# Two cross layers on eight cores: five PSUM banks in one tensor, loads in 256 KB pieces released per product, eight whole groups in place of ten, and new orders

## The chip, the cores and the metric

The kernel runs on the 8 cores of one Trainium2 chip. Each core computes 64 of the 512 batch rows with no exchange between the cores. The metric is the device time in microseconds of the slowest core.

The engines are named as in the profile: PE is TensorE, DVE is VectorE, ACT is ScalarE, POOL is GpSimd, SP is SyncE, which issues most loads. Each works through its own queue in order, and waits on semaphores that other engines raise.

## The reference

```python
x0 = transpose(x, (0, 2, 1))                        # (512, E=32, F=64)
z1 = relu(einsum('ofh,bef,beh->boe', W1, x0, x0) + b1)      # W1: 128 x 64 x 64
direct1, nxt = z1[:, :64, :], z1[:, 64:, :]
hidden1 = transpose(nxt, (0, 2, 1))
z2 = relu(einsum('ofh,bef,beh->boe', W2, x0, hidden1) + b2) # W2: 64 x 64 x 64
y = sum(concatenate([direct1, z2], axis=1), axis=-1)        # (512, 128)
```

For every pair of batch row and embedding index the 64 fields are multiplied pairwise, and a matrix sums the products: layer 1 multiplies x with itself (a symmetric matrix of products, so W1's two triangles are added first), layer 2 multiplies x with the second half of layer 1's output.

## The kernel before

A core has 64 rows x 32 embedding indices = 2048 columns, in four tiles of 512. For each tile the products of layer 1 come in eight groups of 128 x 1024 (numbers 0 to 7), each two terms of the contraction of 128 rows. A product is V times R: V holds the 64 fields twice and, in a second copy, shifted by 32 partitions; R holds the fields turned by a different offset for each of eight numbers n (group n uses R's n-th row block). Layer 2 has four groups "direct" of 1024 (GpSimd, from Hd, the hidden rows) and six groups "turned" of 2048 (VectorE, from Hp, the hidden rows shifted by 32, 64 or 96 partitions).

A group of layer 1 is done in one of two ways:

- **whole**: VectorE writes the product in fp32, and PE multiplies it in fp32 (two matmul records for each of the two terms, line 919).
- **split**: VectorE writes the product, ScalarE rounds it to a high part (line 497), GpSimd subtracts (line 804, the low part), and PE does three rounded matmuls for each term: high with W1's high and low part (line 928), low with W1's high part (line 937).

Ten of the 32 groups are whole, six of tile 0 and four of tile 1. For tile 0, R and V are not loaded: x is loaded once (`x_rows`), split into a high and a low part, and PE writes R's blocks 1 to 7 and V by multiplying with a 0/1 matrix ("selection", lines 858 and 866); ScalarE copies R out of PSUM (line 443). W1 is loaded as pairs in nine pieces into the ring `zp`; each piece is summed (line 631), rounded (line 489) and subtracted (line 638) before split groups can use it; whole groups need only the sum. R of tiles 1 to 3, V, W2 and W1 are loaded by SP.

The order on each engine is a table written out in the file: PE_ORDER, DVE_ORDER, ACT_ORDER, POOL_ORDER. A table PACE says which product must be made before SP issues a load. PSUM has `Vp` (2 banks), `Hp` (3 banks), one bank of acc1 and two of acc2. In tile 0, R's blocks pass through Hp's three banks in turn: a selection matmul waits until the copy three places before it is done. The copy of V for the next tile goes into Vp, so it waits for the last product of the present tile.

PE begins with 11 matmuls on zeros (lines 845 to 849) while x is on its way.

Of the kernel before, what the change touches and what calls it, by code (L numbers as in the profile page):

```python
# [32 lines left out]
F = 64  # L33
# [7 lines left out]
NT = 8  # L41
# [19 lines left out]
PACE = {  # L61
    ('w1', 6): ('whole', 0, 0),
    ('w1', 7): ('whole', 0, 1),
    ('w1', 8): ('whole', 0, 3),
    ('v', 1): ('whole', 0, 3),
    ('r', 1, 0): ('whole', 0, 2),
    ('r', 1, 1): ('split', 0, 6),
    ('r', 1, 2): ('split', 0, 5),
    ('r', 1, 3): ('whole', 0, 7),
    ('r', 1, 4): ('whole', 0, 4),  # L70
    ('w2', 1): ('whole', 0, 4),
    ('w2', 0): ('split', 1, 4),
    ('v', 2): ('split', 1, 5),
    ('r', 2, 0): ('split', 1, 5),
    ('r', 2, 1): ('whole', 1, 0),
    ('r', 2, 2): ('turned', 0, 5),
}
# [12 lines left out]
    ("repeat h", 0, 3), ("low", 1, 4), ("repeat h", 0, 1), ("squares", 1, 0), ("whole", 1, 7), ("whole", 1, 0),  # L90
    ("turned", 0, 5), ("direct", 0, 3), ("turned", 0, 2), ("turned", 0, 6), ("direct", 0, 0), ("direct", 0, 1),
    ("direct", 0, 2), ("high", 1, 5), ("high", 1, 6), ("low", 1, 5), ("low", 1, 6), ("turned", 0, 3), ("high", 2, 2),
    ("high", 2, 3), ("low", 2, 2), ("low", 2, 3), ("high", 2, 1), ("high", 2, 4), ("squares", 2, 0), ("high", 2, 7),
    ("low", 2, 1), ("low", 2, 4), ("low", 2, 7), ("turned", 0, 7), ("turned", 0, 4), ("direct", 1, 1),
    ("direct", 1, 3), ("turned", 1, 4), ("turned", 1, 3), ("direct", 1, 0), ("turned", 1, 6), ("turned", 1, 2),
    ("high", 2, 5), ("high", 2, 0), ("high", 2, 6), ("low", 2, 5), ("low", 2, 0), ("low", 2, 6), ("turned", 1, 5),
    ("direct", 1, 2), ("high", 3, 2), ("high", 3, 5), ("high", 3, 4), ("high", 3, 7), ("low", 3, 2), ("high", 3, 3),
    ("squares", 3, 0), ("low", 3, 5), ("low", 3, 4), ("low", 3, 7), ("turned", 1, 7), ("direct", 2, 1),
    ("turned", 2, 4), ("turned", 2, 2), ("turned", 2, 6), ("low", 3, 3), ("high", 3, 6), ("high", 3, 0),
    ("high", 3, 1), ("low", 3, 6), ("low", 3, 0), ("low", 3, 1), ("turned", 2, 7), ("turned", 2, 3), ("turned", 2, 5),  # L100
    ("direct", 2, 2), ("direct", 2, 0), ("direct", 2, 3), ("turned", 3, 5), ("direct", 3, 2), ("turned", 3, 4),
    ("turned", 3, 2), ("direct", 3, 1), ("direct", 3, 3), ("turned", 3, 7), ("turned", 3, 6), ("direct", 3, 0),
    ("turned", 3, 3),
# [5 lines left out]
    ("selection", 0, 0), ("split x", 0, 0), ("w1 sum", 0, 0), ("first half", 0, 0), ("whole", 0, 0), ("whole", 0, 1),  # L109
    ("whole", 0, 3), ("w1 sum", 0, 3), ("whole", 0, 2), ("split", 0, 6), ("split", 0, 5), ("whole", 0, 7),  # L110
    ("squares weights", 0, 0), ("whole", 0, 4), ("squares low", 0, 0), ("split", 1, 3), ("whole", 1, 2),
    ("split", 1, 4), ("whole", 1, 1), ("split", 1, 5), ("hidden low", 0, 0), ("whole", 1, 7), ("squares low", 1, 0),
    ("whole", 1, 0), ("turned", 0, 5), ("split", 1, 6), ("turned", 0, 2), ("turned", 0, 6), ("split", 2, 2),
    ("split", 2, 3), ("turned", 0, 3), ("split", 2, 1), ("turned", 0, 7), ("split", 2, 4), ("turned", 0, 4),
    ("split", 2, 7), ("split", 2, 5), ("squares low", 2, 0), ("turned", 1, 4), ("split", 2, 0), ("split", 2, 6),
    ("turned", 1, 3), ("turned", 1, 6), ("join", 0, 0), ("squares low", 3, 0), ("turned", 1, 2), ("sums", 0, 0),
    ("split", 3, 2), ("turned", 1, 5), ("split", 3, 5), ("turned", 1, 7), ("split", 3, 4), ("split", 3, 7),
# [928 lines left out]
```

## Time and profile before

| | us |
|---|---|
| runs shown (3) | 128.21, 128.15, 126.0 |
| median | 128.15 |
| profiled execution | 126.91 |
| its span on the slowest core (core 1) | 124.6 |
| spans of all cores | 121.7 to 124.6 |

| engine | busy us | share | instructions |
|---|---|---|---|
| PE | 115.5 | 93% | 461 |
| DVE | 101.5 | 81% | 79 |
| ACT | 74.5 | 60% | 114 |
| POOL | 100.1 | 80% | 58 |

The time of an execution is longer than the span from the first to the last instruction of its slowest core, here by 2.3 us. The matmul's busy time is modelled: its records overlap, so the distance between starts tells what one costs. The loads move 11.68 MB, most of it in the first 35 us. The granted clock of TensorE stands at full level in all 40 slices of the page.

### The profile page before, as it was taken

What the parts mean: (1) busy time and instruction counts of PE and PEld (TensorE: products, weight loads), DVE (VectorE), ACT (ScalarE), POOL (GpSimd) and SP (SyncE); (2) the same over time, 40 slices, a digit from 0 to 9 for tenths busy, and PEclk for the clock granted to TensorE, in tenths of its full rate; (3) what the DMA queues carried; (4) which work ended last, traced back from release to release, by engine and by line L of the source; (5) the groups of instructions that cost most, each with busy time, mean ns of one, the idle gap of its engine ahead of it and who ended that gap; (6) DMA issues with size and microseconds to landing.
All of it is one profiled execution on the core that took longest, in us unless ns stands there. A gap on an engine that the chain in (4) does not pass through costs nothing.

```text
span 124.6 us, 1413 instructions; the slowest of 8 cores (121.7 to 124.6 us)
## 1 busy us (share of the span) xinstructions
PE 115.5 (93%) x461; PEld 55.2 (44%) x461; DVE 101.5 (81%) x79; ACT 74.5 (60%) x114; POOL 100.1 (80%) x58
## 2 busy tenths in 40 slices
PE   6939989888999999999999999999999999999960
PEld 2424435554733345686333284575336533333310
DVE  0349992699999999979697999779999906999923
ACT  4239799685387632599958624999951229902022
POOL 0026999999999999599998999899999999991000
PEclk9999999999999999999999999999999999999999
DMA  3694998968838300369400000300000030000000
GB/s 85 163 312 120 201 198 237 319 180 204 239 120 285 132 3 0 84 128 371 181 0 0 0 0 4 80 0 0 5 0 0 0 84 0 0 0 0 0 8 3
DMA packets 6966, 11.68 MB, mean 94 GB/s; under 512 B 1264, under 2 KB 1776, under 8 KB 6960
## 3 DMA queue, kind: packets, MB, share of 16 engines
q1 hardware_dynamic: 6336, 10.72, 30.1%
q10 hardware_dynamic: 624, 0.88, 3.3%
q8 instruction: 3, 0.05, 0.2%
q14 instruction: 3, 0.02, 0.0%
HBM read 10.78 MB, written 0.03 MB: 87 GB/s over the span
## 4 chain that ended last, share of the span: by engine, by line
PE 71%; DVE 1%; ACT 1%; issue 0%
PE acc L975 45%; PE acc L928 14%; PE acc L937 8%; PE acc L919 3%; DVE sums L765 1%; PE acc L946 1%; PE acc L945 1%; PE Hp L887 1%; ACT rows L589 0%; PE acc L887 0%; DVE joined L759 0%; ACT low_half L584 0%
## 5 line engine op out<-in xcount | busy, mean ns | idle before, releaser
L729 DVE TENSOR_TENSOR z<-Hp,R 128x2048 f32<-128x2048 f32 x24 | 54.0, 2282 | 7.3 <-ACT Hp L574 6.1
L804 POOL TENSOR_TENSOR x_lo<-x,x_hi 128x1024 fp32r<-128x1024 f32 x22 | 52.1, 2394 | 2.8 <-ACT x_hi L497 2.7
L975 PE MATMUL acc<-z,w_sb 128*64 128x512 f32 x192 | 43.9, 595 | 0.0
L826 POOL TENSOR_TENSOR zp<-Hd,R 128x1024 f32<-128x1024 f32 x16 | 37.5, 2383 | 0.2 <-ACT Hd L539 0.2
L687 DVE TENSOR_TENSOR x<-Vp,R 128x1024 f32<-128x1024 f32 x22 | 26.2, 1215 | 3.8 <-DMA R<-turned 3.5
L497 ACT ACTIVATE x_hi<-x 128x1024 fp32r<-128x1024 f32 x22 | 22.9, 1054 | 10.7 <-DVE x L687 9.3
L975 PEld LDWEIGHTS acc<-z,w_sb 128*64 128x64 f32 x192 | 13.3, 136 | 26.6 <-issue 24.6
L928 PE MATMUL acc<-x_hi,w_hi 128*128 128x512 f32 x44 | 18.3, 415 | 1.0 <-ACT x_hi L497 0.8
L574 ACT ACTIVATE Hp<-Hd 32x512 f32<-32x512 f32 (+1 forms) x30 | 17.8, 594 | 1.5 <-DMA Hd<-hid 1.1
L919 PE MATMUL acc<-z,w_whole 128*128 128x512 f32 x38 | 17.4, 595 | 0.4 <-POOL w_whole L631 0.4
L928 PE MATMUL acc<-x_hi,w_lo 128*128 128x512 f32 x44 | 17.4, 395 | 0.0
L975 PE MATMUL acc<-zp,w_sb 128*64 128x512 f32 x64 | 15.4, 592 | 0.0
L638 POOL TENSOR_TENSOR w_lo<-w_whole,w_hi 128x256 fp32r<-128x256 f32 (+1 forms) x9 | 6.2, 695 | 9.2 <-ACT w_hi L489 9.1
L937 PE MATMUL acc<-x_lo,w_hi 128*128 128x512 f32 x44 | 12.1, 397 | 0.0
L928 PEld LDWEIGHTS acc<-x_hi,w_hi 128*128 128x128 f32 x44 | 8.3, 188 | 6.7 <-issue 4.1
L687 DVE TENSOR_TENSOR z<-Vp,R 128x1024 f32<-128x1024 f32 x9 | 10.8, 1214 | 0.0
L919 PEld LDWEIGHTS acc<-z,w_whole 128*128 128x128 f32 x38 | 7.1, 189 | 8.4 <-issue 6.5
L937 PEld LDWEIGHTS acc<-x_lo,w_hi 128*128 128x128 f32 x44 | 8.2, 188 | 2.7 <-POOL x_lo L804 0.8
L928 PEld LDWEIGHTS acc<-x_hi,w_lo 128*128 128x128 f32 x44 | 8.3, 188 | 2.0 <-issue 0.2
L975 PEld LDWEIGHTS acc<-zp,w_sb 128*64 128x64 f32 x64 | 4.6, 137 | 9.1 <-issue 8.6
L457 ACT ACTIVATE Vp<-V 32x512 f32<-32x512 f32 x12 | 7.1, 593 | 0.1
L589 ACT ACTIVATE rows<-joined,b_sb 64x512 f32<-64x512 f32 (+1 forms) x5 | 3.0, 628 | 5.5 <-DVE joined L759 5.4
(50 smaller groups left out, 65.6 us busy)
## 6 DMA issues: line engine op xcount, KB each, us to landing
R<-turned SPq DMA_DIRECT2D x3, 1024.0 KB, 7.8
R<-turned SPq DMA_DIRECT2D x5, 512.0 KB, 7.1
zp<-w_pairs SPq DMA_DIRECT2D x7, 256.0 KB, 6.0
w_sb<-w SPq DMA_DIRECT2D x2, 512.0 KB, 6.6
R<-turned SPq DMA_DIRECT2D x3, 256.0 KB, 5.2
V<-v_rows SPq DMA_DIRECT2D x3, 256.0 KB, 4.2
Hd<-hid ACTq DMA_DIRECT2D x6, 128.0 KB, 2.3
zp<-w_pairs SPq DMA_DIRECT2D x2, 128.0 KB, 5.8
```

Source lines behind the costliest of these rows:

```text
L457: last = nc.scalar.activation(Vp[to:to + 32, 1, 0:w], v_of(t)[q:q + 32], ACT.Copy)
L497: nc.scalar.activation(x1_hi[:, s % PART_RING, :], x1[:, s % X_RING, :], ACT.Copy).then_inc(hi_made, 1)
L574: last = nc.scalar.activation(Hp[to:to + size, c - 1, 0:w], Hd[q:q + size, t % H_SLOTS, 0:w], ACT.Copy)
L638: builder.tensor_tensor(w1_lo[:, some, :], w1_whole[:, some, :], w1_hi[:, some, :].bitcast(f32), ALU.subtract).then_inc(w1_split[part], 1)
L687: return nc.vector.tensor_tensor(to.rearrange("p (n c w) -> p n c w", c=NC1, w=w), Vp[:, :, 0:w].unsqueeze(1).to_broadcast(shape), r_of(t) ...
L729: nc.vector.tensor_tensor(z[:, place % Z_RING, :].rearrange("p (n w) -> p n w", w=w), Hp[:, c - 1, 0:w].unsqueeze(1).to_broadcast([128, kg ...
L804: nc.gpsimd.tensor_tensor(x1_lo[:, s % PART_RING, :], x1[:, s % X_RING, :], x1_hi[:, s % PART_RING, :].bitcast(f32), ALU.subtract).then_in ...
L826: nc.gpsimd.tensor_tensor(zp[:, place % ZP_RING, :].rearrange("p (n w) -> p n w", w=w), Hd[:, t % H_SLOTS, 0:w].unsqueeze(1).to_broadcast( ...
L919: last = nc.tensor.matmul(acc[:, 0:w], w1_whole[:, k, :], z[:, place % Z_RING, n * w:(n + 1) * w], start=first and n == 0, stop=final and ...
L928: last = nc.tensor.matmul(acc[:, 0:w], w1_part[:, k, :], x1_hi[:, s % PART_RING, n * w:(n + 1) * w], start=first and n == 0 and w1_part is ...
L937: last = nc.tensor.matmul(acc[:, 0:w], w1_hi[:, k, :], x1_lo[:, s % PART_RING, n * w:(n + 1) * w], start=False, stop=final and k == ks[-1])
L975: last = nc.tensor.matmul(acc2[half * O2:(half + 1) * O2, t % 2, 0:w], w2_sb[:, j * kg + n, :], group[:, n * w:(n + 1) * w], start=first a ...
```

## The change

- The ten whole groups become eight: tile 1 keeps two (numbers 2 and 3) and has six split groups.
- `Vp` and `Hp` become one tensor `banks` of five banks. V of tile 0 uses banks 0 and 1, V of later tiles banks 2 and 3; R's blocks pass through banks 2 to 4; the shifted hidden rows use banks 4, 0 and 1. So the copy of V for tile 1 waits for R's seventh copy, no longer for tile 0's last product, and the hidden rows' second and third shift wait for tile 0's last product instead.
- x's rounding is halved between ScalarE and VectorE. The selection matrix is loaded with 64 rows in place of 128, and converted half by VectorE, half by GpSimd.
- R of tiles 1 and 2 is loaded in eight pieces each of 256 KB, W2 in four in place of two. PACE now holds 29 loads back in place of 15, W1's third piece and all that follow it among them.
- The first piece of W1 is summed by GpSimd in place of VectorE. ScalarE makes the first two copies of R ahead of the first rounding of W1.
- All four orders are new.

```diff
-R_CHUNKS = {0: [(0, 1)], 1: [(0, 1), (1, 2), (2, 4), (4, 6), (6, 8)], 2: [(0, 2), (2, 4), (4, 8)], 3: [(0, 4), (4, 8)]}
+R_CHUNKS = {0: [(0, 1)], 1: [(n, n + 1) for n in range(NT)], 2: [(n, n + 1) for n in range(NT)], 3: [(0, 4), (4, 8)]}
+PACE = {
+    ('w1', 2): ('x high', 0, 0),
+    ('w1', 3): ('x high', 0, 0),
+    ('w1', 4): ('split x', 0, 0),
+    ('w1', 5): ('copy r', 0, 2),
+    ('v', 1): ('copy r', 0, 3),
+    ('w1', 6): ('whole', 0, 1),
+    ('w1', 7): ('whole', 0, 3),
+    ('w1', 8): ('copy r', 0, 6),
+    ('r', 1, 0): ('split', 0, 5),
+    ('r', 1, 1): ('whole', 0, 4),
+    ('r', 1, 2): ('split', 0, 6),
...
-        Vp = pb("Vp", [128, NC1, W])
-        Hp = pb("Hp", [128, NC2 - 1, W])
+        banks = pb("banks", [128, NC1 + NC2 - 1, W])
...
+        def v_banks(t):
+            return banks[:, 0:NC1] if t == 0 else banks[:, NC1:2 * NC1]
+        def h_bank(c):
+            return banks[:, (4, 0, 1)[c - 1]]
+        def r_bank(place):
+            return banks[:, NC1 + place % R_BANKS, 0:WIDTHS[0]]
...
-                nc.scalar.activation(x_parts[0:F], x_first, ACT.Copy).then_inc(x_high, 1)
+                nc.scalar.activation(x_parts[0:F, 0:W // 2], x_first[:, 0:W // 2], ACT.Copy).then_inc(x_high, 1)
...
-                if x >= 0:
+                if t == 1:
+                    act.wait_ge(r_copied, NT - 1)
+                if t > 1 and x >= 0:
                     act.wait_ge(x_made, x + 1)
...
+            def convert_selection():
+                pool.wait_ge(selection_loaded, 16)
+                nc.gpsimd.tensor_copy(select[0:F], select_half).then_inc(select_ready_second, 1)
+                pool.wait_ge(select_ready_second, 1)
```

On GpSimd, from the program's start (w_whole<-zp is the sum of a W1 piece, w_lo its low part), before:

```order
L1038 MEMSET const-uint8-127 128x1
L797 UNCONDITIONAL_BRANCH [waits barrier_Pool_Activation_PE_DVE_SP_gather]
L638 ISA
L638 TENSOR_TENSOR w_lo<-w_whole,w_hi 128x128 [waits w1_rounded,w1_summed0]
L631 TENSOR_TENSOR w_whole<-zp 128x128 [waits w1_loaded1]
L631 TENSOR_TENSOR w_whole<-zp 128x256 [waits w1_loaded2]
```

and in the changed kernel:

```order
L1098 MEMSET const-uint8-127 128x1
L842 UNCONDITIONAL_BRANCH [waits barrier_Pool_Activation_PE_DVE_SP_gather]
L855 CAST select_rounded<-low_half 64x380 [waits selection_loaded]
L668 ISA
L668 TENSOR_TENSOR w_whole<-zp 128x128 [waits w1_loaded0,select_ready_second]
L668 TENSOR_TENSOR w_whole<-zp 128x128 [waits w1_loaded1]
L675 TENSOR_TENSOR w_lo<-w_whole,w_hi 128x128 [waits w1_rounded,w1_summed0]
L668 TENSOR_TENSOR w_whole<-zp 128x256 [waits w1_loaded2]
```

The cast and the sum of piece 0 come in front. The row "ISA" after the branch is the instruction that reloads GpSimd's library; it stood at the head of the block, and stands behind the cast now.

On ScalarE, from the first rounding (R<-Hp and R<-banks are the copies of R's blocks), before:

```order
L438 ACTIVATE x_hi<-V 64x512 [waits x_loaded]
L489 ACTIVATE w_hi<-w_whole 128x128 [waits w1_summed0]
L443 ACTIVATE R<-Hp 128x512 [waits r_repeated] x3
L489 ACTIVATE w_hi<-w_whole 128x128 [waits w1_summed1]
L468 ACTIVATE sq_hi<-acc 128x512 [waits v_repeated]
L480 ACTIVATE acc<-acc 128x512 [waits sq_made]
```

and in the changed kernel:

```order
L472 ACTIVATE x_hi<-V 64x256 [waits x_loaded]
L477 ACTIVATE R<-banks 128x512 [waits r_repeated] x2
L526 ACTIVATE w_hi<-w_whole 128x128 [waits w1_summed0]
L477 ACTIVATE R<-banks 128x512 [waits r_repeated]
L505 ACTIVATE sq_hi<-acc 128x512 [waits v_repeated]
L517 ACTIVATE acc<-acc 128x512 [waits sq_made]
L526 ACTIVATE w_hi<-w_whole 128x128 [waits w1_summed1]
L477 ACTIVATE R<-banks 128x512 [waits r_repeated]
```

Two copies of R now stand ahead of the first rounding of W1, the third still behind it.

## Rows read from the trace of the kernel before

**Rows 1.** Span and mean granted clock of the cores.

```profile
core 1: 124.6 us, clock 1.000
...
core 7: 121.7 us, clock 0.993
```

**Rows 2.** The chain that ended last, core 1: start us, us, what.

```profile
31.26 0.47 PE acc L887
...
33.82 3.43 PE acc L919 x8
...
52.91 0.93 PE acc L937 x4
53.85 1.87 PE acc L928 x8
...
78.66 0.22 issue
...
98.87 21.63 PE acc L975 x100
...
120.53 0.38 ACT low_half L584
```

**Rows 3.** Timeline of PE: start us, us, engine, line, operation [idle before].

```profile
5.36 0.59 PE L858 MATMUL Hp<-x_hi,select_rounded 128*128 128x512 f32 x1
...
9.10 0.47 PE L858 MATMUL Hp<-x_hi,select_rounded 128*128 128x512 f32 x1 [1.98 <-ACT R L443]
...
25.25 0.47 PE L928 MATMUL acc<-x_hi,w_hi 128*128 128x512 f32 x1 [0.78 <-ACT x_hi L497]
```

**Rows 4.** Timeline of DVE, core 1, the first 36 us.

```profile
3.32 0.36 DVE L656 CAST select_rounded<-low_half 128x380 fp32r<-128x380 f16 x1 [2.19 <-DMA low_half<-selection]
4.39 0.68 DVE L661 TENSOR_TENSOR x_hi<-V,x_hi 64x512 fp32r<-64x512 f32 x1 [0.72 <-ACT x_hi L438]
7.84 0.29 DVE L631 TENSOR_TENSOR w_whole<-zp 128x128 f32<-128x128 f32 x1 [2.76 <-DMA zp<-w_pairs]
...
22.79 1.23 DVE L687 TENSOR_TENSOR x<-Vp,R 128x1024 f32<-128x1024 f32 x1 [3.46 <-DMA R<-turned]
```

**Rows 5.** Timeline of ACT, core 1, the first 36 us.

```profile
8.16 0.31 ACT L489 ACTIVATE w_hi<-w_whole 128x128 fp32r<-128x128 f32 x1 [3.80 <-DVE w_whole L631]
8.38 1.55 ACT L443 ACTIVATE R<-Hp 128x512 f32<-128x512 f32 x3
...
19.47 2.41 ACT L457 ACTIVATE Vp<-V 32x512 f32<-32x512 f32 x4
```

**Rows 6.** Timeline of POOL, core 1.

```profile
8.62 0.45 POOL L638 TENSOR_TENSOR w_lo<-w_whole,w_hi 128x128 fp32r<-128x128 f32 x1 [8.18 <-ACT w_hi L489]
...
25.18 7.07 POOL L804 TENSOR_TENSOR x_lo<-x,x_hi 128x1024 fp32r<-128x1024 f32 x3 [0.24 <-ACT x_hi L497]
...
96.25 16.36 POOL L826 TENSOR_TENSOR zp<-Hd,R 128x1024 f32<-128x1024 f32 x7
```

**Rows 7.** Groups by form: instruction, shapes, count | busy us, mean ns | idle before.

```profile
L804 POOL TENSOR_TENSOR x_lo<-x,x_hi 128x1024 fp32r<-128x1024 f32 x22 | 52.1, 2394 | 2.8 <-ACT x_hi L497 2.7
...
L687 DVE TENSOR_TENSOR x<-Vp,R 128x1024 f32<-128x1024 f32 x22 | 26.2, 1215 | 3.8 <-DMA R<-turned 3.5 <-POOL x_lo L804 0.3
...
L631 POOL TENSOR_TENSOR w_whole<-zp 128x128 f32<-128x128 f32 x1 | 0.5, 455 | 0.0
```

**Rows 8.** Waits of POOL: us in total, times, longest.

```profile
POOL x_lo L804 <- ACT x_hi L497: 2.7, 4, 1.5
```

**Rows 9.** Loads: count, KB each, us to landing; core 1, then core 5 at 13.5 us.

```profile
R<-turned SPq DMA_DIRECT2D x3, 256.0 KB, 5.2
...
R<-turned SPq DMA_DIRECT2D x1, 256.0 KB, 7.3
```

**Rows 10.** Timeline of core 7, POOL and DVE, 5 to 8 us.

```profile
6.61 0.45 POOL L638 TENSOR_TENSOR w_lo<-w_whole,w_hi 128x128 fp32r<-128x128 f32 x1 [6.17 <-ACT w_hi L489]
...
5.82 0.29 DVE L631 TENSOR_TENSOR w_whole<-zp 128x128 f32<-128x128 f32 x1 [0.90 <-DMA zp<-w_pairs]
```

More of the change, by code:

```diff
@@ L90 @@
[L90 to L103, printed above, removed]
+    ("repeat v", 0, 2), ("repeat r", 0, 4), ("repeat r", 0, 5), ("repeat r", 0, 6), ("first half", 0, 0),
+    ("repeat r", 0, 7), ("whole", 0, 0), ("whole", 0, 1), ("whole", 0, 3), ("whole", 0, 4), ("whole", 0, 2),
@@ L104 @@
+    ("direct", 3, 2), ("direct", 2, 0), ("turned", 3, 2), ("direct", 3, 3), ("turned", 3, 6),
 ]
 DVE_ORDER = [
[L109 to L117, printed above, removed]
@@ L118 @@
-    ("split", 3, 3), ("turned", 2, 4), ("split", 3, 6), ("split", 3, 0), ("turned", 2, 2), ("turned", 2, 6),
-    ("join", 1, 0), ("split", 3, 1), ("turned", 2, 7), ("turned", 2, 3), ("turned", 2, 5), ("sums", 1, 0),
-    ("turned", 3, 5), ("turned", 3, 4), ("turned", 3, 2), ("turned", 3, 7), ("join", 2, 0), ("turned", 3, 6),
-    ("turned", 3, 3), ("sums", 2, 0), ("join", 3, 0), ("join", 3, 1), ("sums", 3, 0), ("sums", 3, 1),
+    ("split x high", 0, 0), ("selection", 0, 0), ("split x", 0, 0), ("first half", 0, 0), ("whole", 0, 0),
@@ new lines @@
+    ("whole", 0, 1), ("whole", 0, 3), ("w1 sum", 0, 3), ("squares low", 0, 0), ("split", 0, 5), ("whole", 0, 4),
+    ("split", 0, 6), ("whole", 0, 2), ("whole", 0, 7), ("split", 1, 0), ("split", 1, 1), ("whole", 1, 2),
+    ("whole", 1, 3), ("squares weights", 0, 0), ("split", 1, 5), ("split", 1, 4), ("squares low", 1, 0),
+    ("split", 1, 7), ("hidden low", 0, 0), ("split", 1, 6), ("turned", 0, 7), ("turned", 0, 2), ("turned", 0, 4),
+    ("split", 2, 0), ("turned", 0, 5), ("split", 2, 5), ("split", 2, 6), ("turned", 0, 6), ("turned", 0, 3),
@@ L139 @@
+    ("relu z2", 1, 0), ("high", 3, 2), ("take hidden", 3, 0), ("take direct", 3, 0), ("turn", 3, 2), ("turn", 3, 1),
     ("turn", 3, 3), ("take z2", 2, 0), ("relu z2", 2, 0), ("take z2", 3, 0), ("take z2", 3, 1), ("relu z2", 3, 0),
@@ L362, in pace @@
                 what, t, g = PACE.get(load, (None, 0, 0))
+                if what == "x high":
+                    sp.wait_ge(x_high, 1)
+                if what == "split x":
+                    sp.wait_ge(x_low, 1)
+                if what == "copy r":
+                    sp.wait_ge(r_copied, g)
+                if what == "first half":
+                    sp.wait_ge(first_half_made, 1)
                 if what == "split":
```

184 lines of the change are left out of this document (110 added, 74 removed).

## The prediction

> **What bounds the kernel now.** Read the cores first [rows 1]: they run the same program, yet their spans go from 121.7 to 124.6 us, so something differs from core to core. Core 1 is the slowest and all that follows is read there. Its span is 124.6 us of an execution of 126.91 us (2.3 us lie outside), and the median of the three runs shown is 128.15 us.
>
> The chain of waits [rows 2] is TensorE from 31.26 us to 120.5 us, 89.2 us with a single hole of 0.22, and then 4.1 us of closing sums on ScalarE and VectorE. From 31.26 us on the kernel is bound by the amount of TensorE work. Before that it is bound by arrival, and the timeline [rows 3] shows it: TensorE starts its first copy of x at 5.36, stands for 2.0 us until 9.10 and for 0.8 us until 25.25. How much is that in all? By the spacing of the chain a whole group of products takes 3.43/2 = 1.715 us, a split group 1.87/2 + 0.93/2 = 1.40 us (its high part 0.93), a single matmul 1.87/8 = 0.23 us [rows 2]. Between 5.34 and 31.26 stand 10 copies of x (2.33), 8 whole groups (13.72), 2 split groups (2.80), 2 high parts (1.87) and 2 squares (0.47): 21.2 us in 25.9. So **4.7 us** are gaps.
>
> Where they come from: VectorE waits for the first piece of W1 until 7.84 [rows 4]; ScalarE has the rounding of that piece queued ahead of its copies of R, waits 3.80 us, and copies from 8.38 [rows 5]; TensorE needs a copied bank before its next selection. Later VectorE waits 3.46 us for R of tile 1 until 22.79 [rows 4], while the shifted copy of V for tile 1 runs until 21.9 [rows 5] because it may not overwrite the banks of tile 0.
>
> **The change, part by part.**
>
> *Groups.* Ten whole groups become eight: TensorE does 2 x (1.715 - 1.40) = 0.63 us less. GpSimd does two low parts more, 2 x 2.39 = 4.8 us [rows 7], ScalarE two high parts more, under TensorE's work; VectorE's products stay 32.
>
> *Floor.* TensorE without any gap: 5.34 + 21.2 + 89.2 - 0.22 - 0.63 = 114.9, plus the tail of 4.1 = a span of 119.0 (121.3 as an execution). Start and tail stay: the warm-up matmuls end at 5.3 and x's low half at 4.39 + 0.68 = 5.07 [rows 4]. Halving x's rounding spares ScalarE half of one short activation, but VectorE now does the other half and half the selection ahead of the low half, so I count nothing. The closing sums are the same instructions.
>
> *Start.* Only W1 pieces 0 and 1 now follow x and R at once. The first piece was there at 5.82 on core 7 [rows 10] and 7.84 on core 1 [rows 4]; with five pieces fewer beside it I take 6.3, nearer the good core. Its sum is now GpSimd's, 0.46 [rows 7], so 6.8. ScalarE copies R 1 and 2 until 7.1 (0.52 each, from 1.55 for three [rows 5]), rounds piece 0, and ends copy 3 at 7.9. TensorE does copies 4 and 5 by 7.2, copy 6 at 8.0: gap 0.8. Copy 7 waits for ScalarE's copy 4, which has two squares and a rounding ahead of it: 9.9 instead of 9.1, gap 0.8. Then tile 0's whole groups follow to 19.5; the last wants W1's piece 8, released by copy 6 at 11.2, with 6.6 us to land and be summed.
>
> *Tile 1.* V's copy goes to other banks, so it runs when ScalarE's seventh R copy is done, about 13.5 to 16.5, before R is there. R of tile 1 now comes in eight pieces of 256 KB, the first released by split (0,5), at 12.0, issued about 12.5 behind the two small loads. A 256 KB piece of R landed in 5.2 us (median) [rows 9]: 17.7. VectorE then makes splits (1,0), (1,1) and whole (1,2), 1.2 each [rows 7]: 21.3; TensorE was free at 19.5, gap 1.8. The rest of the pieces come ahead of their use. What the ten loads more cost is bounded by the chain: no piece of it after 31 us waits for a load [rows 2], so nothing there, and a late R is kept for the range.
>
> A rule speaks against the finer loads: the Trainium skill, "DMA: Bandwidth & Descriptors", section Bandwidth, asks for transfers of 1 MiB or more. By it the ten additional loads would lose bandwidth and R would land later than 17.7, which would move the sum towards the late pieces of rival 1.
>
> *Sum.* Gaps 0.8 + 0.8 + 1.8 = 3.4 in place of 4.7, and 0.22 + 0.63 gone: TensorE ends at 114.9 + 3.4 = 118.3, span 122.4, **124.7 us** as an execution, 2.2 less than before.
>
> *GpSimd, the second chain.* It is busy without much rest: from 8.62 to 25.18 it does the weights and two low parts, and from 25.18 to 112.6 twenty low parts and sixteen products, 87.4 us [rows 6], of which 2.7 it waited for high parts [rows 8]. Now: start 6.3, plus 16.6 and 0.45 for the additional sum = 23.3; plus 87.4 and 4.7 = 115.4; then TensorE has its last direct group and one turned group to do, 12 matmuls of 0.216 [rows 2] = 2.6: 118.0. Without the waits it is 115.3. So it meets TensorE's own end at 118.3, with nothing to spare: every microsecond that GpSimd starts late goes to the end.
>
> *Cast on GpSimd.* No row shows one. From below, VectorE's cast of 380 columns, 0.36 [rows 4]; from above, a two-input instruction of 128 columns, 0.46 [rows 7], three times: 1.4. I take 0.7, since it has one input on the slower engine. From the selection's landing at 3.3 [rows 4] it ends at 4.0, before TensorE is free at 5.34; even 1.4 is hidden.
>
> *The library reload.* GpSimd's queue holds an ISA instruction, the reload of its library, ahead of the first two-input instruction. Before, it stood right at the block's start, in front of 6 us of nothing; now it stands behind the cast, so from 4.0 on. Its length is in no row. From below it is 0; from above, core 7's first operation stands at 6.61 after the last constant at about 0.44, 6.17 us [rows 10], and there ScalarE's rounding explains the start as well. I take under 2.3 us (then it ends before the first piece lands at 6.3) because on core 7 the wait is put down to ScalarE [rows 10], and keep 6.17 for the range.
>
> **Rivals.**
>
> *1. The reload is long and now lies bare; this one is slower than before.* At 6.17 the first sum is at 10.2, 3.9 late. ScalarE's queue has the rounding of piece 0 in front of R's copy 3, TensorE's copy 6 and first product wait for that, and the loads are paced by those copies: nothing catches up. Span 122.4 + 3.9 = 126.3, execution **128.6 us**, 1.3% above before; with R's pieces landing in 7.3, as one did on core 5 [rows 9], 2.1 more: 130.7. It decides from 2.3 us upward, and breaks even at 2.3 + 2.2 = 4.5. For it: the place in the queue; against it: nothing in the trace had to wait for it. The Trainium skill, "GPSIMD Engine Reference", section 2.1 Instruction dispatch, gives about 6 us (5.95 measured) for the first call to a freshly loaded kernel. By that figure this rival would be the result; no run here shows it yet.
>
> *2. GpSimd becomes the bound.* It starts as forecast but waits twice as much, 5.4 in place of 2.7, since it trails TensorE by 1 to 3 us through tiles 2 and 3 and its rings of buffers are unchanged. GpSimd's last product ends at 118.1, TensorE at 120.7, span 124.8, execution 127.1. For it: 5.3 us of new work on an engine that waits 2.7 in 87; against it: the lateness itself takes its waits away.
>
> *3. The floor nearly.* The first piece lands at 5.8 and R a microsecond under its median: gaps of 1.2, execution 122.5.
>
> **Numbers.** Forecast (gaps of 2 to 4 us) 0.45; rival 1 0.30; rival 2 0.13; rival 3 0.12. The forecast's sum is 124.7; scaled to the median of the runs shown (128.15/126.91) it is 125.9; I give 125.0, nearer the sum. The range takes in rival 3 at its 122.5 and rival 1 at 128.6, with a little more: 122.5 to 128.9; outside it are the reload with late pieces, and less than the floor's case. A measurement of this kernel tells 2%, 2.5 us, from no change. The forecast stands right at that bound (2.2 of 126.9), so it gives 0.25 to faster and 0.20 to no change; rival 3 gives 0.12 to faster; rival 2 gives 0.11 to no change and 0.02 to slower; rival 1, with its price open from 2.3 up and the late pieces on top, 0.15 to no change and 0.15 to slower. Faster 0.37, same 0.46, slower 0.17.
>
> **What would show it.** In the changed kernel's trace: GpSimd's first sum at 6.3 to 6.8 (a start near 10 is rival 1, and TensorE's first product then starts after 10.5); copies of R running from 6 us; TensorE continuous from about 21 us and two groups of whole products fewer; VectorE's wait for R at about 17 us; GpSimd's last product ending at 113 to 116; TensorE's last matmul at 118. I am wrong if holes appear on TensorE after 32 us (rival 2), or if the first piece of W1 lands no earlier with fewer pieces behind it.

## The result and the profile after

The changed kernel takes **134.22 us** (median of 4 runs, 133.13 to 138.86) against 127.89 us for the kernel before: a ratio of 1.060, 95% interval 1.053 to 1.067. The forecast was 125.0 us in a range of 122.5 to 128.9, so the prediction missed, and on the wrong side. In some executions several or all cores have a granted TensorE clock near 0.83 and take over 10% longer, in the first group of runs below all of them; so each ratio compares kernels that were timed together.

The profiled execution took 133.13 us. The spans of its cores are to be read first, as in [rows 1]:

```profile
core 3: 122.4 us, clock 1.000
core 4: 131.3 us, clock 0.987
```

Seven of eight cores end at 121.2 to 122.4 us; core 3 ends at the forecast's span of 122.4 to the tenth. One core takes 131.3, and the slowest core is the metric. All four executions of this kernel look like this: 1, 2, 3 and 4 of the 8 cores end at 126.7 to 137.1 us, and nearly all others at 121 to 122.6. So it is not "the kernel became slower" but "something that costs a core some 9 us (5 to 15) hits ten of the 32 cores, and so each of the four executions". Before, the cores lay between 121.7 and 124.6 [rows 1].

The page's table of engines and the slices, core 4 (busy tenths in 40 slices of 3.3 us; PEclk is the granted clock):

```profile
PE 117.3 (89%) x465; PEld 56.8 (43%) x465; DVE 106.4 (81%) x79; ACT 76.3 (58%) x116; POOL 105.7 (81%) x62
...
PE   6989995739999999997669999999999999999970
...
PEclk9999999985999999999999999999999999999999
```

There are two holes in PE's row, near 20 to 29 us and near 59 to 69 us. Behind the first some time is lost at a lower clock as well: PEclk falls to 8 and 5. The chain of waits shows both holes as pieces that are not TensorE's (start us, us, what), core 4:

```profile
22.68 5.19 DVE w_sq_turn L789
28.47 0.51 PE acc L1005
...
41.91 9.59 PE acc L1035 x44
...
54.38 6.07 DMA Hd<-hid
...
69.82 8.73 PE acc L1035 x40
...
104.68 22.49 PE acc L1035 x104
```

and the same places in the chain of core 3:

```profile
24.78 0.24 PE acc L1005
...
36.47 9.70 PE acc L1035 x44
...
60.93 8.73 PE acc L1035 x40
...
95.79 22.49 PE acc L1035 x104
```

Subtract row by row: core 4 is 3.7 us late at the squares (line 1005), 5.4 at the block of 44 turned matmuls, 8.9 at the block of 40, and 8.9 at the last block. So there are two losses: **5.4 us before 42 us, and 3.5 us between 42 and 70 us.** Nothing is lost or made up behind that.

**The first loss** is one small instruction. The squares' weights (line 789, the 128 x 128 "parity product" of two operands in SBUF, then line 793, the sum behind it) stand on VectorE behind whole (1,3) in the changed kernel; in the kernel before they stood ahead of whole (0,4), at 14.5 to 16.5 us, and the product took 0.32 to 0.80 us there in all eight cores. The timelines of VectorE and GpSimd, core 4:

```profile
20.39 2.78 POOL L675 TENSOR_TENSOR w_lo<-w_whole,w_hi 128x256 fp32r<-128x256 f32 x4
...
22.60 5.26 DVE L789 TENSOR_SCALAR w_sq_turn<-w_sq,parity_sb 128x128 f32<-128x128 f32 x1
...
23.14 4.63 POOL L849 TENSOR_TENSOR x_lo<-x,x_hi 128x1024 fp32r<-128x1024 f32 x2
...
28.47 0.51 PE L1005 MATMUL acc<-sq_hi,w_sq_parts 128*128 128x512 f32 x1 [3.17 <-DVE w_sq_parts L793]
...
29.49 1.06 ACT L534 ACTIVATE x_hi<-x 128x1024 fp32r<-128x1024 f32 x1 [7.79 <-DVE x L730]
...
30.63 2.40 POOL L849 TENSOR_TENSOR x_lo<-x,x_hi 128x1024 fp32r<-128x1024 f32 x1 [2.85 <-ACT x_hi L534]
```

and VectorE on core 3:

```profile
22.07 0.44 DVE L789 TENSOR_SCALAR w_sq_turn<-w_sq,parity_sb 128x128 f32<-128x128 f32 x1
```

with GpSimd beside it:

```profile
21.02 2.83 POOL L675 TENSOR_TENSOR w_lo<-w_whole,w_hi 128x256 fp32r<-128x256 f32 x4
23.81 11.87 POOL L849 TENSOR_TENSOR x_lo<-x,x_hi 128x1024 fp32r<-128x1024 f32 x5
```

The same instruction takes 5.26 us in one core and 0.44 in the other (0.36 to 0.65 in all seven). On core 4 it is *held*: it ends at 27.86, when GpSimd's run, which has had no pause since 13.67, is over at 27.77. On the seven other cores it ends 0.08 to 0.10 us behind the end of the single w_lo instruction of 0.7 us that GpSimd is in (on core 3 at 22.51, behind one that ends at 22.43). So in every core it waits for GpSimd to end something; the cores differ in what. The run on core 4 ends for want of work: GpSimd's next low part needs a product that VectorE has queued behind the held instruction. On core 3, where VectorE goes on, GpSimd has no pause there at all. The length of the hold is thus set by how far VectorE was ahead of GpSimd, here two low parts of 2.35 us. Behind it on VectorE stand the products of tile 1, so ScalarE waits 7.8 us, GpSimd then 2.85, and TensorE 3.2. The Trainium skill says in "Advanced Engine Details and Errata", section "VectorE Performance Modes", that in VectorE's two-port mode (source and destination in SBUF are among its conditions) the second port is the one it shares with GpSimd, and that the two can block each other. The trace agrees as far as the operands and the neighbour go; how long such a block lasts is what the rows above measure.

**The second loss** is a transfer. Issues of loads, core 4, then core 3 (start us, time of issue):

```profile
53.85 1.15 ACTq L588 DMA_DIRECT2D Hd<-hid  x2
...
54.29 0.95 SPq L423 DMA_DIRECT2D R<-turned  x2
...
60.48 1.21 ACT L611 ACTIVATE banks<-Hd 64x512 f32<-64x512 f32 x2 [3.81 <-DMA Hd<-hid]
```

```profile
48.51 1.13 ACTq L588 DMA_DIRECT2D Hd<-hid  x2
...
49.79 0.99 SPq L423 DMA_DIRECT2D R<-turned  x2
...
51.58 1.20 ACT L611 ACTIVATE banks<-Hd 64x512 f32<-64x512 f32 x2
```

ScalarE issues two small loads of hidden rows (128 KB each) as soon as TensorE's tile is done; SP issues R of tile 3, two of 1 MB, as soon as tile 0's last turned and last direct products are made. On core 3 the small loads go out 1.28 and 0.75 us ahead of the first large one. On core 4 TensorE is later by 5.3 us and SP's release by 4.5, so the large load goes out between the two small ones, and the second small one shares the engines with 2 MB.

### The profile page after: what moved, and what is told of

The parts are those of the page before. It is cut to its first block, busy times and chain, and to the rows that moved or that the text cites. A ratio compares the mean times of both kernels' runs of the same rounds, so it can differ in the third digit from the quotient of the medians.

```text
span 131.3 us, 1463 instructions; the slowest of 8 cores (121.2 to 131.3 us)
## 1 busy us (share of the span) xinstructions
PE 117.3 (89%) x465; PEld 56.8 (43%) x465; DVE 106.4 (81%) x79; ACT 76.3 (58%) x116; POOL 105.7 (81%) x62
## 4 chain that ended last, share of the span: by engine, by line
PE 64%; DMA 12%; ACT 9%; DVE 8%; issue 4%; SPq 1%; ACTq 0%; DVEq 0%
PE acc L1035 39%; PE acc L988 15%; PE acc L997 7%; DMA Hd<-hid 5%; DMA R<-turned 4%; DVE w_sq_turn L789 4%; DMA low_half<-selection 3%; ACT R L477 2%; ACT banks L611 2%; DVE z L730 2%; ACT x_hi L534 2%; PE acc L1005 1%; PE acc L1006 1%; DVE x_hi L699 1%; ACT low_half L621 1%
## 5 line engine op out<-in xcount | busy, mean ns | idle before, releaser
L849 POOL TENSOR_TENSOR x_lo<-x,x_hi 128x1024 fp32r<-128x1024 f32 x24 | 56.9, 2400 | 8.8 <-ACT x_hi L534 8.7
L772 DVE TENSOR_TENSOR z<-banks,R 128x2048 f32<-128x2048 f32 x24 | 53.9, 2280 | 8.0 <-ACT banks L611 7.9
L534 ACT ACTIVATE x_hi<-x 128x1024 fp32r<-128x1024 f32 x24 | 25.3, 1056 | 18.9 <-DVE x L730 18.5
L730 DVE TENSOR_TENSOR x<-banks,R 128x1024 f32<-128x1024 f32 x24 | 28.7, 1216 | 3.2 <-POOL x_lo L849 1.5
L611 ACT ACTIVATE banks<-Hd 32x512 f32<-32x512 f32 (+1 forms) x30 | 17.8, 594 | 5.3 <-DMA Hd<-hid 4.8
L988 PE MATMUL acc<-x_hi,w_lo 128*128 128x512 f32 x48 | 19.6, 409 | 0.0
L979 PE MATMUL acc<-z,w_whole 128*128 128x512 f32 x30 | 13.6, 599 | 1.5 <-DVE z L730 1.5
L621 ACT ACTIVATE low_half<-acc 64x512 f32<-64x512 f32 (+1 forms) x5 | 2.4, 501 | 11.3 <-PE acc L1035 11.2
L730 DVE TENSOR_TENSOR z<-banks,R 128x1024 f32<-128x1024 f32 x7 | 8.2, 1211 | 0.0
L494 ACT ACTIVATE banks<-V 32x512 f32<-32x512 f32 x12 | 7.1, 593 | 0.1
```

The lines of the kernel that those rows point to most:

```text
L494: last = nc.scalar.activation(v_banks(t)[to:to + 32, 1, 0:w], v_of(t)[q:q + 32], ACT.Copy)
L534: nc.scalar.activation(x1_hi[:, s % PART_RING, :], x1[:, s % X_RING, :], ACT.Copy).then_inc(hi_made, 1)
L611: last = nc.scalar.activation(h_bank(c)[to:to + size, 0:w], Hd[q:q + size, t % H_SLOTS, 0:w], ACT.Copy)
L730: return nc.vector.tensor_tensor(to.rearrange("p (n c w) -> p n c w", c=NC1, w=w), v_banks(t)[:, :, 0:w].unsqueeze(1).to_broadcast(shape), ...
L772: nc.vector.tensor_tensor(z[:, place % Z_RING, :].rearrange("p (n w) -> p n w", w=w), h_bank(c)[:, 0:w].unsqueeze(1).to_broadcast([128, kg ...
L849: nc.gpsimd.tensor_tensor(x1_lo[:, s % PART_RING, :], x1[:, s % X_RING, :], x1_hi[:, s % PART_RING, :].bitcast(f32), ALU.subtract).then_in ...
```

## The experiments

Twelve runs, in four groups: in each the kernel before was timed beside them. Line numbers differ a little from version to version; the names of the tiles identify an instruction.

Theory: the 9 us are two losses, VectorE held beside GpSimd at the squares' weights, and the hidden rows' load behind tile 3's R. Rivals: the reload and GpSimd's load (the prediction's), a late W1, and only one of the two losses as the real one.

### 1. The squares' weights early, twice

```diff
-    ("split", 0, 6), ("whole", 0, 2), ("whole", 0, 7), ("split", 1, 0), ("split", 1, 1), ("whole", 1, 2),
-    ("whole", 1, 3), ("squares weights", 0, 0), ("split", 1, 5), ...
+    ("split", 0, 6), ("whole", 0, 2), ("whole", 0, 7), ("squares weights", 0, 0), ("split", 1, 0), ("split", 1, 1),
+    ("whole", 1, 2), ("whole", 1, 3), ("split", 1, 5), ...
```

(ScalarE's rounding of them moves ahead of its high part (0,6) in the same way.)

> The changed kernel with one instruction group moved: the squares' weights (VectorE's parity product and its sum, with ScalarE's rounding) stand ahead of split (1,0), where VectorE waits for R, and where GpSimd does short sums of 0.7 us. Theory 1 (the parity product collides with GpSimd's long run of low parts): no core shows it above 1 us, all spans 121 to 123 us, the execution 123.5 to 125. Theory 2 (it waits for its own data or for its code, wherever it stands): some cores still take 5 us in it and the time stays at 133 to 134. Theory 3 (the outliers come from the finer loads and the order of them): spans of 131 remain, without the long parity product.

Measured with TensorE's granted clock near 0.82 in all cores: 147.99 us, ratio 1.033 [1.028, 1.039]. The product took 0.28 to 0.43 us in all eight cores, so the first loss was gone. But the time was not, since the second loss was now in every core. Core 3:

```profile
50.90 0.93 SPq L423 DMA_DIRECT2D R<-turned  x2
...
53.29 1.35 ACTq L588 DMA_DIRECT2D Hd<-hid  x2
...
62.19 1.20 ACT L611 ACTIVATE banks<-Hd 64x512 f32<-64x512 f32 x2 [5.88 <-DMA Hd<-hid]
```

Against core 3 of the same version at full clock (next run) the small loads go out 5.2 us later and the large ones, which wait for products of VectorE and GpSimd, only 2.0 us, so both large loads are ahead of the small ones. That pointed to a repair by itself (4 below) and to the question what happens at full clock.

> The changed kernel with the squares' weights and ScalarE's rounding of them ahead of split (1,0), and tile 3's loads left where the change has them; run once before on a chip with all clocks at 0.82. If the collision with the hidden rows' load is a result of TensorE being late (by a low clock or by the held VectorE), then here at full clock it does not happen in any core, Hd lands in 2.3 to 2.5 us, the spans are 121.5 to 123 and the time is 124.5 to 125.3: the position alone is the whole loss. If the collision is there at full clock too, Hd takes 5 to 6 us in some cores and the time is 127 to 129.

Measured: 131.84 us (131.24 to 133.74, the median of the five executions in which no core had the low clock; 132.66 with the sixth, where two cores had 0.84), ratio 1.034 [1.010, 1.058]. **The theory that the position alone is the loss fell**, and even the other expectation, 127 to 129, was too low. In the profiled execution the spans were 121.9 to 122.6 in six cores and 131.3 and 131.7 in two. Core 2 was held nowhere (the product took 0.54 us) and was merely 0.8 us later than the median core; its issues and the stretch behind them (us, then busy us of each engine, clock, DMA share, GB/s):

```profile
49.24 1.13 ACTq L588 DMA_DIRECT2D Hd<-hid  x2
...
49.67 0.96 SPq L423 DMA_DIRECT2D R<-turned  x2
...
59.61 1.20 ACT L611 ACTIVATE banks<-Hd 64x512 f32<-64x512 f32 x2 [7.57 <-DMA Hd<-hid]
...
54.00:60.00 6.00, 2.86 (x13) 1.97 (x11) 0.00 (x0) 0.39 (x1) 2.54 (x2) 1.00 1.01 319
60.00:66.00 6.00, 3.35 (x8) 2.71 (x9) 5.09 (x4) 5.83 (x10) 2.38 (x1) 0.57 0.07 24
```

In this version the first small load leads the first large one by 0.82 to 0.88 us in the cores that end well and by 0.43 and 0.44 in the two that do not, with 1.13 us for the issue of both: there the large load gets ahead of the second small one. A lead 0.4 us shorter costs 9 us: ScalarE waits 7.6 us, TensorE 5.8, and the stretch from 60 to 66 us has a granted clock of 0.57. So the collision is a loss of its own, for which no held VectorE is needed. (Core 6 began late, with 2.25 us in line 793, and collided too.) The lead is not all that decides: on core 2 of the changed kernel's second profile (4 below) both small loads went out ahead, by 0.84 and 0.31 us, and the second still took 7.2 us.

### 2. Another engine for the product

```diff
+                nc.scalar.activation(w1_sq_turn[:], w1_sq[:], ACT.Copy, scale=parity_sb[:, 0:1]).then_inc(sq_weights, 1)
                 nc.scalar.activation(w1_sq_hi[:], w1_sq[:], ACT.Copy).then_inc(sq_rounded, 1)
...
-                nc.vector.tensor_scalar(w1_sq_turn[:], w1_sq[:], parity_sb[:, 0:1], None,
-                                        ALU.mult).then_inc(sq_weights, 1)
```

> The changed kernel with the parity product at its place in time, but done by ScalarE ahead of the rounding; VectorE keeps only the sum behind it. Theory 1: the stall is gone, since ScalarE's operation shares nothing with GpSimd; spans 121 to 123.5, the execution 124 to 125.5. If the remaining two-input sum of VectorE collides as well, it shows 2 to 5 us in some cores. Theory 2 (its data or its code are late): ScalarE or VectorE waits there in its place, 133 us. Theory 3 (loads): 131 in some core, as before.

Measured beside the first run: 148.77 us, ratio 1.036 [1.032, 1.041]. The time is that of the first run because the second loss is there in every core. The sum that is left on VectorE took 0.34 to 0.75 us in seven cores, in core 6:

```profile
22.07 5.69 DVE L791 SCALAR_TENSOR_TENSOR w_sq_parts<-w_sq_hi,parity_sb,w_sq_turn 128x128 fp32r<-128x128 f32 x1
...
22.95 4.67 POOL L847 TENSOR_TENSOR x_lo<-x,x_hi 128x1024 fp32r<-128x1024 f32 x2
```

The hold is not a matter of that one instruction; another with its operands in SBUF, in that place, is held as long, again until GpSimd's run ends at 27.6.

### 3. A probe in the kernel before

The kernel before with one more such product, whose result nothing reads, behind split (1,4), beside GpSimd's low parts.

```diff
+    ("split", 1, 4), ("probe", 0, 0),
...
+                    nc.vector.tensor_scalar(w1_sq_turn[:], w1_sq[:], parity_sb[:, 0:1], None,
+                                            ALU.mult).then_inc(probed, 1)
```

> The kernel before, with one parity product more (its result is not used) on VectorE behind split (1,4), at about 26.2 us, while GpSimd runs three low parts of 2.4 us back to back (25.2 to 32.2). Theory 1: it takes 2 to 6 us in some or all of the cores in place of 0.33, and the execution of the kernel before becomes 3 to 8 us longer (130 to 136). Theory 2 (its own data or code): 0.35 us everywhere, time unchanged within 1 us (126 to 128). Theory 3: the same as theory 2.

Measured: 144.58 us, ratio 1.008 [1.004, 1.011]. The probe took 1.45 to 2.04 us in all eight cores; the same product, at 14.7 to 15.8 us of this run beside GpSimd's instructions of 0.7 us, took 0.29 to 0.85. I had expected 2 to 6 us and 3 to 8 us on the time, which grew by 0.8% only. Core 1:

```profile
23.62 4.89 POOL L821 TENSOR_TENSOR x_lo<-x,x_hi 128x1024 fp32r<-128x1024 f32 x2
...
24.62 1.47 DVE L778 TENSOR_SCALAR w_sq_turn<-w_sq,parity_sb 128x128 f32<-128x128 f32 x1
```

It ends at 26.09, 0.08 us behind the first of GpSimd's two instructions. The product waits for the end of the instruction that GpSimd is in. That is the mild form: one boundary. In the changed kernel it is either that, or all of GpSimd's run. The mild form is everywhere: in all fourteen profiled executions of this case, wherever an instruction of GpSimd ends during a squares' product or sum, that product or sum ends 0.08 to 0.22 us behind the end of one. In the fourteen cases in which GpSimd stands idle the sum takes 0.35 us.

### 4. Tile 3's R later, and both repairs

```diff
+    ('r', 3, 0): ('split', 2, 7),
```

> The changed kernel, stall and all, with the two 1 MB loads of R for tile 3 held back until split (2,7) is made, some 6 us later. Theory 1 with its second part (in a stalled core these loads go in between the two loads of the hidden rows, which then land in 6.1 us in place of 2.4): the parity product still takes 5 us in some core, the hidden rows land in 2.3 to 2.5 everywhere, stalled cores come to 127 to 129 in place of 131.3, the execution to 129.5 to 131.5. If the second part is wrong, stalled cores stay at 131 to 132 and the execution at 133 to 134.

Measured with the granted clock near 0.83: 146.35 us, ratio 1.021 [1.018, 1.024]. The hidden rows land in 2.2 to 2.5 us in all cores; seven cores end at 139.0 to 139.8, and core 3, with VectorE held for 5.71 us, at 144.4. The same kernel again at full clock, to price the hold alone:

> The changed kernel with tile 3's first load of R released by split (2,7), the squares' weights left where the change has them; run once before on a chip with all clocks at 0.82, now for the price of the held VectorE alone at full clock. Theory: in one to three of eight cores of nearly every execution VectorE's parity product or the sum behind it takes 5 to 6 us beside GpSimd's run without pause; that core starts tile 1's block of 44 turned matmuls at about 42 where the others start at 36.5, loads the hidden rows in 2.3 us as all others, and ends 5.0 to 5.9 us behind them: spans 127 to 128.5, time 129.5 to 131. Rival: the held cores make the delay up behind 54 us, where the changed kernel's held cores lost 3.5 us more, so that the time is 125 to 127 and the collision of the loads is the whole loss.

Measured: 130.35 us (129.83 to 130.47), ratio 1.026 [1.013, 1.038]. In the profiled execution six of eight cores were held, cores 2 and 7 as examples:

```profile
21.95 6.26 DVE L790 TENSOR_SCALAR w_sq_turn<-w_sq,parity_sb 128x128 f32<-128x128 f32 x1
...
23.48 4.64 POOL L850 TENSOR_TENSOR x_lo<-x,x_hi 128x1024 fp32r<-128x1024 f32 x2
...
core 2: 128.7 us, clock 0.973
```

```profile
21.93 0.50 DVE L790 TENSOR_SCALAR w_sq_turn<-w_sq,parity_sb 128x128 f32<-128x128 f32 x1
...
core 7: 122.4 us, clock 1.000
```

The held cores end at 127.3 to 128.7, the two others at 122.5 and 122.4: **the hold costs 4.9 to 6.3 us, and without the collision it stays at that.** In the four executions 6, 4, 2 and 2 of the cores ended above 126, which is more than the one to three expected. As core 2 shows at 21.95 and core 7 at 21.93, the arrival alone does not decide it; nor does the place inside GpSimd's instruction, as core 3 was held 0.40 us into one and core 6 let go 0.36 us into one.

Both repairs together (diffs 1 and 4):

> The changed kernel with both edits: the squares' weights early (as in the first experiment) and R of tile 3 held back until split (2,7). Theory (two independent losses: VectorE's stall behind GpSimd, and the hidden rows' loads behind R of tile 3): no instruction of the squares' weights over 1 us, the hidden rows land in 2.3 to 2.5 us in all cores, spans within 1.5 us of each other. On a chip whose granted clock is full: spans 121 to 122.5, execution 124 to 125, 1.5 to 3% below the kernel before. On one at a clock of 0.82: spans 139 to 140, execution 141 to 142.5, 1 to 2% below. If there is a third loss, some core stays 5 us behind the others.

Measured, all cores at full clock: **124.94 us** (124.49 to 125.89, 5 runs), ratio **0.985** [0.976, 0.994], a gain clear of no change but under the 2% that the prediction asked for; the spans of all 40 cores lie between 121.6 and 124.1. In the profiled execution the product took 0.30 to 0.89 us. Beside it, the changed kernel once more:

> The changed kernel as it is, once more, beside the others on one chip. Theory: one or more cores stalled by 5 us in the parity product in nearly every execution, 3 to 6% slower than the kernel before; at a clock of 0.82 the hidden rows land late in every core, also in those without a stall.

Measured: 136.57 us, ratio 1.067 [1.050, 1.084]; three cores of the profiled execution were held for 5.98, 5.54 and 5.96 us (cores 1, 2 and 6) and ended at 134.3, 131.5 and 133.7. The two kernels differ by 11.6 us (10.5 by the two fastest executions of the changed one, on which the ratio rests) and in nothing but the place of the squares' weights in two orders and one release. That covers the whole miss of 9.2 us, and the version with both repairs beats both kernels.

The later release alone, in the kernel before:

> The kernel before with R of tile 3 held back until split (2,7). Theory: at full clock its hidden rows land in 2.3 us already, so no change (within 1%); at a clock of 0.82 they landed in 7 to 8 us, and this edit alone brings them to 2.3 and makes the kernel 1 to 2.5% faster. The rival (the hidden rows' landing is covered by other work) says no change at either clock.

Measured: 125.92 to 127.08 us in the four executions at full clock, ratio 0.997 [0.990, 1.003]. The kernel before has no collision at full clock that this could lift (its hidden rows land in 2.2 to 2.6 us in all cores), so the gain above is not a gift of the later load. What was expected at the low clock is not shown: no profile of this version was taken there.

### 5. A probe where the weights had been

The version with both repairs, with the probe of experiment 3 behind whole (1,3).

> The version with both repairs and one more parity product, whose result nothing reads, on VectorE behind whole (1,3), where the changed kernel has the squares' weights. Theory (VectorE is held beside GpSimd's run without pause, and everything of VectorE behind it is late): in one to three of eight cores the probe takes 5 to 6 us, in the others 0.4 to 1, the stalled cores' spans are 3 to 6 us longer than the others', and the time is 128 to 131. Rival (what costs is that the squares' matmuls are late, as TensorE waits for their weights): the probe may be held, but the squares' weights are ready and TensorE has tile 1's queue to go on with: 125 to 126. Second rival (the hold is chance of that place's semaphore wait, not of the operation): no core is held, 125.

Measured: 124.64 and 125.1 us in the executions in which all cores had the full clock, 141.3 and 142.1 in two in which two cores had 0.85; the ratio from the former, 0.983 [0.960, 1.007]. The probe took 0.32 to 0.62 us in all eight cores:

```profile
22.87 0.62 DVE L822 TENSOR_SCALAR w_sq_turn<-w_sq,parity_sb 128x128 f32<-128x128 f32 x1
```

**This went against my theory.** It stands beside the same instructions of GpSimd, in the same place, and was held in none of the eight cores; nor in the other executions, as far as the spans of their cores at full clock (122.0 to 123.2) show it. So GpSimd's run without pause is not enough for the long hold. It does not set the bad place apart from the good ones either: where the squares' weights stand early, GpSimd also runs without pause (on core 1 of the version with both repairs from 12.91 us on, the product at 17.01). There the product was held in none of the 72 cores of nine profiles, at the place of the changed kernel in 12 of 40. What else the changed kernel has at that place the probe does not have: line 793 right behind the product, and ScalarE's rounding of the same weights, which ends 0.3 to 0.9 us before the product starts, 0.88 or 0.89 us on the eleven cores held there and on thirteen of the free ones. What decides between one boundary and the whole run stays open.

### 6. What the start and the banks are worth

The version with both repairs, with W1's pieces released as in the kernel before:

```diff
-    ('w1', 2): ('x high', 0, 0),
-    ('w1', 3): ('x high', 0, 0),
-    ('w1', 4): ('split x', 0, 0),
-    ('w1', 5): ('copy r', 0, 2),
-    ('w1', 6): ('whole', 0, 1),
+    ('w1', 6): ('whole', 0, 0),
...
```

> The kernel with both edits, with W1's nine pieces paced as in the kernel before (pieces 2 to 5 free, 6 to 8 after whole 0, 1 and 3). If the early landing of W1's first piece comes from the pieces held back, it lands 0.5 to 2.5 us later (5.8 to 7.8 in place of 5.1 to 5.4), the first product with it, and the spans are 0.5 to 2 us longer than with both edits. If the order of ScalarE's queue did it alone, no change.

Measured: 125.33 us (124.25 to 127.39), ratio 0.985 [0.971, 0.998], the same as with both repairs. The first sum starts at 4.9 to 8.5 us instead of 5.5 to 6.9, so the late release makes the start even rather than earlier. The median time does not show it; the one core whose first sum starts at 8.5 has its first whole product at 10.26 and a span of 123.9.

The version with both repairs, with V of tile 1 waiting for tile 0's last product again:

```diff
-                if t > 1 and x >= 0:
+                if x >= 0:
                     act.wait_ge(x_made, x + 1)
...
-    ("copy v", 1, 0), ("w1 high", 0, 5), ("squares weights high", 0, 0), ("high", 0, 6),
-    ("w1 high", 0, 7), ...
+    ("w1 high", 0, 5), ("squares weights high", 0, 0), ("high", 0, 6),
+    ("copy v", 1, 0), ("w1 high", 0, 7), ...
```

> The version with both repairs, but V's copy for tile 1 waits for tile 0's last first-layer products again, as in the kernel before, and ScalarE makes that copy behind its rounding of split (0,6). Theory: V of tile 1 is then ready some 1 us later (the last product of tile 0 ends at about 17, the copy's matmul and ScalarE's eviction take 0.5 to 1 us behind it), VectorE and TensorE stand for that long once, and the end comes 0.7 to 1.5 us later: 125.7 to 126.5. Rival: tile 1's first piece of R, which lands at about 18, hides the copy, and the fifth bank is worth nothing: 124.9.

Measured: 130.65 us (129.79 to 131.66), ratio 1.031 [0.999, 1.064]: 5.7 us above the version with both repairs, and 5.6 to 6.0 above the two executions of experiment 5 that were timed beside it, with the profiled spans at 127.6 to 129.9 against 122.1 to 123.2. My expectation of 0.7 to 1.5 was far too small, though the interval of the ratio just reaches no change. Core 3:

```profile
18.93 2.40 ACT L495 ACTIVATE banks<-V 32x512 f32<-32x512 f32 x4
...
21.37 2.35 DVE L731 TENSOR_TENSOR x<-banks,R 128x1024 f32<-128x1024 f32 x2 [3.04 <-ACT banks L495]
...
24.91 5.40 PE L980 MATMUL acc<-z,w_whole 128*128 128x512 f32 x8 [3.96 <-DVE z L731]
...
25.00:31.00 6.00, 6.00 (x12) 2.84 (x13) 3.34 (x3) 1.18 (x2) 6.00 (x4) 0.72 0.78 153
```

The copy is five activations of 0.6 us, 3.0 in all, and VectorE waits for them; TensorE stands for 3.96 us where it stood for 0.82 (core 4, both repairs), and works behind that at a granted clock of 0.72 for 6 us. The squares start at 29.74 instead of 24.18, 5.6 us late. This version also has its ScalarE order changed, and the order around it was written for the early copy, so the 5.6 us are what this order would lose without the fifth bank, not what the bank brought over the kernel before: that kernel did the late copy under other work and R came later anyway.

## Why the prediction was wrong, step by step

Where a core is neither held nor meets the collision, the sum was right to a few tenths, partly by luck; core 3, the slowest of the seven good cores of the changed kernel, shows it:

```profile
6.59 0.88 POOL L668 TENSOR_TENSOR w_whole<-zp 128x128 f32<-128x128 f32 x2 [1.76 <-DMA zp<-w_pairs]
...
17.54 2.36 DVE L730 TENSOR_TENSOR x<-banks,R 128x1024 f32<-128x1024 f32 x2 [0.43 <-DMA R<-turned]
...
21.08 3.27 PE L979 MATMUL acc<-z,w_whole 128*128 128x512 f32 x7 [0.32 <-DVE z L730]
...
94.37 18.70 POOL L877 TENSOR_TENSOR zp<-Hd,R 128x1024 f32<-128x1024 f32 x8
...
118.31 0.39 ACT low_half L621
```

- **Start.** First sum forecast at 6.3 to 6.8: 6.59 on this core, 4.95 to 6.79 over the eight. The first product was late (9.06 here, 8.43 on core 4, where the forecast's copy 6 at 8.0 makes it 8.2), and copy 7 was late here and on time on core 4 (10.55 and 9.92, forecast 9.9).
- **Tile 1.** R's first piece forecast at 17.7: VectorE goes on at 17.54 (18.06 on core 4). The gap ahead of tile 1 was forecast at 1.8: 0.32 here, 1.48 on core 4. TensorE was free at 20.8 us here, forecast 19.5, so late start and short gap cancel: that is the luck. The pieces of 256 KB took 4.2 us (median, 3.9 on core 4) instead of the 5.2 of [rows 9], the first of tile 1 4.4 (5.6 on core 4). The Trainium skill, "DMA: Bandwidth & Descriptors", section Bandwidth, would have had ten more and smaller loads lose bandwidth. Here none is seen: 228 GB/s from 5 to 35 us on this core, 224 on core 1 of the kernel before, and the measurement decides.
- **End.** TensorE forecast to end at 118.3, span 122.4: 118.3 and 122.4. With both repairs the execution is 124.94, the sum's 124.7 and 0.2; the saving against the kernel before is 1.5%, forecast 1.7.
- **GpSimd.** Forecast to end at 115.4 and to have nothing to spare; it ends at 94.37 + 18.70 = 113.1, since it waits for no high part behind the start (2.7 us in [rows 8]). That term was 2.3 us too large, at the lower end of the range given, and rival 2 did not come.
- **Cast.** 0.49 to 0.71 us over the eight cores, forecast 0.7.
- **Reload** (rival 1, chance 0.30). It fell. On core 4 the cast is followed by the first sum with 0.35 us between:

```profile
4.33 0.68 POOL L855 CAST select_rounded<-low_half 64x380 fp32r<-64x380 f16 x1 [3.88 <-DMA low_half<-selection]
...
5.36 0.93 POOL L668 TENSOR_TENSOR w_whole<-zp 128x128 f32<-128x128 f32 x2 [0.35 <-DMA zp<-w_pairs]
```

  The reload stands in that gap, so it holds GpSimd up by 0.35 us at most. The Trainium skill, "GPSIMD Engine Reference", section 2.1 Instruction dispatch, has about 6 us for a first call to a freshly loaded kernel; nothing of that is to be seen here.

**The step that failed** is the part "the change part by part": it costed groups, start, tile 1, the cast and the reload, and gave no line to the squares' weights, which the new order moves on VectorE from ahead of whole (0,4) to behind whole (1,3), into GpSimd's run. An instruction of 0.33 us was taken as free without looking at what is beside it at its new place. It costs up to 6.3 us, and 5.4 on the core that set the time. The second failure is of the same kind: "no piece of it after 31 us waits for a load [rows 2], so nothing there" took the loads' cover from the kernel before. The order of issues by two engines, with the first small load 1.3 us ahead on core 3, was the cover; it breaks when a core is late, and adds 3.5 us behind a hold, and up to 9 by itself in the version of experiment 1. A third point is of method: the forecast was made for one core, while the metric is the slowest of eight. Ten of the 32 cores of the four executions were hit, and that was enough to hit all four executions. The prediction's own sign of being wrong did come, holes on TensorE after 32 us, but it was tied to rival 2, GpSimd as the bound, which was not the cause.

The chances went wrong with it. Slower had 0.17, 0.15 of it from the reload and 0.02 from rival 2; the way in which it did become slower was in no rival.

What is shown: the hold and its price (experiment 4, 4.9 to 6.3 us), that it goes when the product moves, the collision without a hold (experiment 1, full clock), and that both removed bring the forecast's time (experiment 4, both). What is argued only: that the shared port is the mechanism of the hold. What stays open: why the product was held in 14 of 32 cores in the one kernel (by their spans), in no core by the probe of experiment 5, and for one boundary only in experiment 3.

## What to carry to other kernels

When an order changes, list every instruction that moves, small ones too, with what the other engines do at the new place: a product of SBUF operands on VectorE beside GpSimd's run is a place with its own price, and its price can differ from core to core. Look for loads that two engines issue within a microsecond of each other, a small urgent one and a large one with slack; tie the large one to a later product rather than trust the distance. For a metric of the slowest of eight cores, read all eight spans, and count an event that a few cores in ten meet, as here, as one that every execution meets.

## What the runs showed of the hardware

- A VectorE product of SBUF operands waits for the end of GpSimd's present instruction (1.45 to 2.04 us beside instructions of 2.4, eight of eight cores of experiment 3; 0.3 to 0.9 us beside instructions of 0.7), and sometimes for all of its queued run: 5.26 to 6.26 us in the twelve held cores of five profiled executions, each ending within 0.15 us of the end of GpSimd's run. The sum of the squares' weights takes 0.35 us beside an idle GpSimd, and 2.25 beside an instruction of 2.4 (core 6 of experiment 1 at full clock).
- After TensorE had stood for 3.17, 3.96 and 5.79 us the mean granted clock was 0.74 (from 28.4 to 34.9 us), 0.72 (25 to 31) and 0.57 (60 to 66). Of the hold's 5.4 us in the profiled execution, 3.7 are there when the squares start and 1.7 came behind that, in good part by the clock: the matmuls at 29 to 32 us start 0.43 us apart, not 0.233, which is the half level of 1.2 GHz against the full one of 2.4.
- A load of 128 KB that lands in 2.2 to 2.6 us alone took 6.1 to 9.9 us when up to 2 MB were issued between or ahead, the engines moving 319 GB/s meanwhile in one such stretch.
- The version of experiment 1 issues the small loads ahead of the large ones in six of eight cores at full clock, and behind them in every core at a granted clock near 0.82: a change of clock changes which transfers meet.
